# Expert tiles with remainders sorted by size in the last seven, in a fused Macaron block

**Profile.** One profiled execution on the slowest core, in us unless ns is written; L12 is line 12 of the kernel. 1 busy time (PEld: TensorE's weight loads), 2 busy tenths in 40 slices (PEclk: granted clock), 3 DMA queues, 4 the chain that ended last, 5 costly groups with the idle time before them and its releaser, 6 DMA issues.

```text
span 421.0 us, 8666 instructions
## 1 busy us (share of the span) xinstructions
PE 383.9 (91%) x3068; PEld 350.8 (83%) x3068; DVE 309.9 (74%) x475; ACT 262.1 (62%) x508; POOL 259.9 (62%) x190
## 2 busy tenths in 40 slices
PE   8978999995898989999999899999998989999894
PEld 7978989995764467899998789999888979998894
DVE  3744445552799799999999999999969845545361
ACT  3314334330497999999999999999545324334230
POOL 7045766653001009999999999999950055666643
PEclk9699999999799999999999999999999899999998
DMA  6928593211300269543544445445246411121210
GB/s 215 339 50 256 109 403 90 46 33 33 100 0 4 54 146 19 177 134 126 156 156 128 128 151 159 127 130 160 76 129 272 104 34 33 40 51 35 53 32 25
DMA packets 42731, 47.48 MB, mean 113 GB/s; under 512 B 13313, under 2 KB 34370, under 8 KB 42178
## 3 DMA queue, kind: packets, MB, share of 16 engines
q1 hardware_dynamic: 37634, 39.72, 32.5%
q0 software_dynamic: 2944, 6.13, 6.1%
q10 hardware_dynamic: 2112, 1.08, 1.2%
HBM read 37.38 MB, written 9.54 MB: 111 GB/s over the span
## 4 chain that ended last, share of the span: by engine, by line
ACT 28%; PE 21%; DVE 16%; POOL 4%; issue 4%; DMA 1%; POOLq 0%; DVEq 0%; ACTq 0%
ACT phase L1057 12%; ACT phase L1067 10%; PE psum L667 9%; DVE phase L973 8%; PE psum L679 4%; POOL w_sb L892 4%; DVE xc L1294 4%; PE psum L1190 2%; PE psum L335 1%; PE psum L655 1%; PE psum L603 1%; ACT dt L927 1%; DVE xc L1290 1%; PE psum L1158 1%; DVE stats L270 1%
## 5 line engine op out<-in xcount | busy, mean ns | idle before, releaser
L892 POOL TENSOR_TENSOR w_sb<-phase,w_sb 128x1024 f32<-128x1024 f32 x62 | 144.6, 2376 | 0.0
L973 DVE TENSOR_TENSOR_SCAN phase<-phase,psum 128x1024 f32<-128x1024 f32 x64 | 142.1, 2272 | 3.0 <-PE psum L1140 2.2
L667 PE MATMUL psum<-phase 128*128 128x128 f32 x736 | 91.3, 276 | 3.4 <-issue 2.1
L667 PEld LDWEIGHTS psum<-phase 128*128 128x128 f32 x736 | 86.5, 192 | 4.6 <-issue 2.4
L373 POOL DMA_INDIRECT phase<-token_rows,token_row x46 | 47.4, 1031 | 56.2 <-DVE token_row L475 26.3
L1057 ACT ACTIVATE phase<-dtxT,B_cols 128x256 f32<-128x256 f32 x192 | 80.5, 517 | 0.2
L1158 PE MATMUL psum<-ident,w_sb 128*128 128x128 f32 x512 | 67.5, 276 | 3.3 <-DVE silu_z L966 0.9
L1067 ACT ACTIVATE phase<-dt,neg_A 128x1024 f32<-128x1024 f32 x64 | 70.4, 1159 | 0.0
L1158 PEld LDWEIGHTS psum<-ident,w_sb 128*128 128x128 f32 x512 | 56.5, 141 | 8.7 <-POOL w_sb L892 6.9
L496 DVE TENSOR_TENSOR phase<-phase,psum 128x512 f32<-128x512 f32 x46 | 31.5, 685 | 41.8 <-PE psum L667 16.8
L1131 PE MATMUL psum<-ident,phase 128*128 128x128 f32 x384 | 55.6, 276 | 1.6 <-DVE phase L973 0.6
(11 more groups left out here) (180 smaller groups left out, 400.6 us busy)
## 6 DMA issues: line engine op xcount, KB each, us to landing
w_sb<-c_rows SPq DMA_DIRECT2D x32, 512.0 KB, 3.9
w_sb<-ffn_w SPq DMA_DIRECT2D x16, 512.0 KB, 7.0
B_diag<-dt SPq DMA_DIRECT2D x4, 1024.0 KB
phase<-B_diag SPq DMA_DIRECT2D x32, 128.0 KB, 3.9
w_sb<-ffn_w SPq DMA_DIRECT2D x8, 256.0 KB, 7.4
token_rows<-x_tok SPq DMA_DIRECT2D x4, 264.0 KB, 4.9
token_rows<-x_tok ACTq DMA_DIRECT2D x4, 264.0 KB, 6.0
x_tok<-attn_x SPq DMA_DIRECT2D x4, 256.0 KB, 4.3
```

What stands on the lines that cost most here:

```text
L667: last = nc.tensor.matmul(psum[:, 2 * k + part, c * P:(c + 1) * P], w1_tile[:, t % W1_RING, part * F + c * P:part * F + (c + 1) * P], xsT_ ...
L892: nc.gpsimd.tensor_tensor(hC[:, k % HC_RING, :], H[:, k % H_RING, :], C_sb[:, j % C_RING, :], ALU.mult).then_inc(M["hC_ready"], 1)
L973: nc.vector.tensor_tensor_scan(H[:, k % H_RING, :], dA[:, k % DECAY_RING, :], dBx_bank[k % SLOTS], 0.0, ALU.mult, ALU.add).then_inc(M["sca ...
```

**Timings so far.**

| | before |
| --- | --- |
| time, median of 3 | 423.56 us (422.55 to 425.32) |
| profiled execution, its own time | 422.78 us |
| span in the trace | 421.0 us |
| PE busy | 383.9 us (91%) |
| DVE busy | 309.9 us (74%) |
| ACT busy | 262.1 us (62%) |
| POOL busy | 259.9 us (62%) |
| granted TensorE clock, mean | 0.976 |

**Reference program.**

```python
def _L0_ffn_ref(hidden_states, router_w, router_b, w1, w2):     # hidden_states: (2, 1024, 128)
    x = hidden_states.reshape(-1, d)
    route = jax.nn.softmax(x @ router_w + router_b, axis=1)      # 8 experts
    max_prob = jnp.max(route, axis=1, keepdims=True)
    max_ind = jnp.argmax(route, axis=1)
    for e in range(num_experts):
        a, g = jnp.split(x @ w1[e], 2, axis=1)                   # w1[e]: 128 x 1024
        y = jax.nn.silu(a) * g @ w2[e]                           # w2[e]: 512 x 128
        out = jnp.where((max_ind == e)[:, None], y, out)
    return (out * max_prob).reshape(b, s, d)

x = x + 0.5 * ffn(layernorm(x)); x = x + mamba(layernorm(x)); x = x + 0.5 * ffn(layernorm(x))
```

**Patch.** The number of tiles stays 23. An expert's whole tiles (its count divided by 128, rounded down) come first, in order of the experts; the remainders of all eight experts follow, the largest first, each in a tile of its own. Tiles 0 to 15 have 128 rows, tiles 16 to 22 have 112, 96, ... 16 rows, and gather, normalise, transpose, matmuls, gate and scatter work on these rows. To rank the remainders, VectorE does a chain of further operations on 8 and 8x8 elements; a token's slot is the sum of a place (two operations of it on GpSimd) and a lift for tokens in a remainder. The expert of each tile needs four further operations on 23x8 elements, placed behind the row numbers of the first 16 tiles. In the first stage the zeros for B_diag, 4 DMAs of 1 MB, are issued when the last gather has landed.

```diff
@@ -46,8 +46,13 @@
     LAG = 2
     EARLY_EXPERTS = 5
     FULL = N // P
-    BIG = float(1 << 30)
+    BIG = float(3 << 29)
     ds = bass.ds
+
+    def rows_of(t):
+        return P if t < FULL else P - (t - FULL + 1) * (P // E)
+
+    assert N % P == 0 and P % E == 0 and SLOT_TILES == FULL + E - 1
     assert D == P and NH == 2 and E == 8 and 2 * S == 32 and SLOT_TILES % 2 == 1
     with ExitStack() as ctx:
...
@@ -370,14 +386,22 @@
                     pool.wait_ge(f["token_row_ready"], 2)
                 if t >= XS_RING:
                     pool.wait_ge(f["ys_ready"], t - XS_RING + 1)
-                nc.gpsimd.indirect_dma_start(xs_sb[:, t % XS_RING, :], None, token_rows,
-                                             bass.IndirectOffsetOnAxis(ap=token_row[:, t:t + 1], axis=0)
+                n = rows_of(t)
+                nc.gpsimd.indirect_dma_start(xs_sb[0:n, t % XS_RING, :], None, token_rows,
+                                             bass.IndirectOffsetOnAxis(ap=token_row[0:n, t:t + 1], axis=0)
                                              ).then_inc(f["xs_loaded"][t % XS_RING], 16)
             def scatter(t):
                 pool.wait_ge(f["ys_ready"], t + 1)
-                nc.gpsimd.indirect_dma_start(into, bass.IndirectOffsetOnAxis(ap=token_row[:, t:t + 1], axis=0),
-                                             ys_sb[:, t % YS_RING, :], None).then_inc(f["ys_stored"][t % YS_RING], 16)
+                n = rows_of(t)
+                nc.gpsimd.indirect_dma_start(into, bass.IndirectOffsetOnAxis(ap=token_row[0:n, t:t + 1], axis=0),
+                                             ys_sb[0:n, t % YS_RING, :], None).then_inc(f["ys_stored"][t % YS_RING], 16)
+
+            place = slot_of[:, 0]
+            pool.wait_ge(f["place_asked"], 1)
+            pool_chain(pool, nc.gpsimd.tensor_tensor(place, place, minus_first[:].unsqueeze(2).broadcast_to([P, E, NT]),
+                                                     ALU.subtract))
+            nc.gpsimd.tensor_tensor(place, place, chosen[:], ALU.mult).then_inc(f["place_ready"], 1)
             pool.wait_ge(f["row_stored"], 16 * NG)
             pool.wait_ge(f["token_row_ready"], 1)
@@ -422,16 +446,33 @@
             chain(dve, nc.vector.tensor_tensor_scan(upto_tile[:], scan_keep[:].rearrange("p e j -> p (e j)"),
                                                     of_tile, 0.0, ALU.mult, ALU.add))
             counts = upto_tile[:].rearrange("p (e j) -> p e j", e=E)[:, :, NT - 1]
-            chain(dve, nc.vector.tensor_scalar(expert_rows[:], counts, (P - 1) / 2.0, BIG, ALU.add, ALU.add))
-            nc.vector.tensor_tensor(upto_tile[:], upto_tile[:], before_less_tile, ALU.add)
-            chain(dve, nc.vector.tensor_tensor_scan(past_row[:], expert_rows[:], minus_big[:], 0.0, ALU.add, ALU.add))
-            chain(dve, nc.vector.scalar_tensor_tensor(out=minus_first[:], in0=expert_rows[:], scalar=-BIG,
-                                                      in1=past_row[:], op0=ALU.add, op1=ALU.subtract))
-            chain(dve, nc.vector.tensor_tensor(slot_of[:], upto_tile[:].rearrange("p (e j) -> p e j", e=E),
-                                               minus_first[:].unsqueeze(2).broadcast_to([P, E, NT]), ALU.subtract))
-            chain(dve, nc.vector.tensor_tensor(slot_of[:], slot_of[:], chosen[:], ALU.mult))
+            per_expert = [P, E, NT]
+            to_pair = [P, E, E]
+            place, lift = slot_of[:, 0], slot_of[:, 1]
+
+            nc.vector.tensor_tensor(counts_less[:], counts, expert_eighth[:, 0, :], ALU.subtract)
+            chain(dve, nc.vector.tensor_scalar(expert_rows[:], counts, -(P - 1) / 2.0, BIG, ALU.add, ALU.add))
+            nc.vector.tensor_scalar(whole_rows[:], expert_rows[:], -BIG, None, ALU.add)
+            nc.vector.tensor_tensor(place.rearrange("p e j -> p (e j)"), upto_tile[:], before_less_tile, ALU.add)
+            nc.vector.tensor_tensor_scan(past_row[:], expert_rows[:], minus_big[:], 0.0, ALU.add, ALU.add)
+
+            chain(dve, nc.vector.scalar_tensor_tensor(out=rest_key[:], in0=expert_rows[:], scalar=-BIG,
+                                                      in1=counts_less[:], op0=ALU.add, op1=ALU.subtract))
+            nc.vector.tensor_tensor(in_rest[:], place, whole_rows[:].unsqueeze(2).broadcast_to(per_expert), ALU.is_ge)
+            nc.vector.tensor_tensor(minus_first[:], whole_rows[:], past_row[:], ALU.subtract
+                                    ).then_inc(f["place_asked"], 1)
+            nc.vector.tensor_scalar(rest_base[:], past_row[:], past_row[:, E - 1:E], -1.0, ALU.subtract, ALU.mult)
+            chain(dve, nc.vector.tensor_tensor(smaller_key[:], rest_key[:].unsqueeze(1).broadcast_to(to_pair),
+                                               rest_key[:].unsqueeze(2).broadcast_to(to_pair), ALU.is_lt))
+            nc.vector.tensor_tensor(in_rest[:], in_rest[:], chosen[:], ALU.mult)
+            chain(dve, nc.vector.tensor_reduce(rest_rank[:], smaller_key[:], AX.X, ALU.add))
+            chain(dve, nc.vector.scalar_tensor_tensor(out=rest_step[:], in0=rest_rank[:], scalar=float(P),
+                                                      in1=rest_base[:], op0=ALU.mult, op1=ALU.add))
+            chain(dve, nc.vector.tensor_tensor(lift, in_rest[:], rest_step[:].unsqueeze(2).broadcast_to(per_expert),
+                                               ALU.mult))
+            dve.wait_ge(f["place_ready"], 1)
             with nc.allow_low_precision(reason="a slot is a whole number below 4096"):
-                chain(dve, nc.vector.tensor_reduce(slot[:], slot_of[:].rearrange("p e j -> p j e"), AX.X, ALU.add))
+                chain(dve, nc.vector.tensor_reduce(slot[:], slot_of[:].rearrange("p a e j -> p j (a e)"), AX.X, ALU.add))
             nc.vector.tensor_scalar(slot_parts_i[:, 0, :], slot[:], LOG_P, None, ALU.arith_shift_right)
             chain(dve, nc.vector.tensor_scalar(slot_parts_i[:, 1, :], slot[:], P - 1, None, ALU.bitwise_and))
             chain(dve, nc.vector.tensor_copy(slot_parts[:], slot_parts_i[:]))
@@ -452,10 +493,12 @@
                                         ALU.is_equal).then_inc(f["at_lane_ready"], 1)
             first, rest = slice(0, FULL), slice(FULL, SLOT_TILES)
             again = slice(0, SLOT_TILES - FULL)
-            past = past_row[:].unsqueeze(1).broadcast_to([P, SLOT_TILES, E])
-            chain(dve, nc.vector.tensor_tensor(tile_past[:], past,
-                                               tile_base[:].unsqueeze(2).broadcast_to([P, SLOT_TILES, E]), ALU.is_le))
-            chain(dve, nc.vector.tensor_reduce(tile_expert_f[:], tile_past[:], AX.X, ALU.add))
+            per_tile = [P, SLOT_TILES, E]
+            base_of_tile = tile_base[:].unsqueeze(2).broadcast_to(per_tile)
+            nc.vector.tensor_tensor(tile_past[:], past_row[:].unsqueeze(1).broadcast_to(per_tile), base_of_tile, ALU.is_le)
+            nc.vector.tensor_tensor(rest_base[:], rest_step[:], past_row[:], ALU.add)
+            chain(dve, nc.vector.scalar_tensor_tensor(out=rest_weight[:], in0=rest_key[:], scalar=0.0,
+                                                      in1=expert_less[:], op0=ALU.is_lt, op1=ALU.mult))
             dve.wait_ge(f["info_psum"], 1)
             own = psum[:, 7, 0:2 * SLOT_TILES].rearrange("p (a t) -> p a t", a=2)
             head = psum[:, 6, 0:2 * SLOT_TILES].rearrange("p (a t) -> p a t", a=2)
@@ -467,6 +510,12 @@
                                     ).then_inc(f["token_row_ready"], 1)
             nc.vector.tensor_tensor(all_row[:], own_row[:], lent_row[:], ALU.add)
+            chain(dve, nc.vector.tensor_tensor(tile_rest[:], rest_base[:].unsqueeze(1).broadcast_to(per_tile),
+                                               base_of_tile, ALU.is_equal))
+            chain(dve, nc.vector.tensor_tensor(tile_rest[:], tile_rest[:],
+                                               rest_weight[:].unsqueeze(1).broadcast_to(per_tile), ALU.mult))
+            chain(dve, nc.vector.tensor_tensor(tile_past[:], tile_past[:], tile_rest[:], ALU.add))
+            chain(dve, nc.vector.tensor_reduce(tile_expert_f[:], tile_past[:], AX.X, ALU.add))
             nc.vector.tensor_copy(tile_expert[:, first], tile_expert_f[:, first])
             nc.vector.tensor_scalar(beyond[:], tile_expert_f[:, rest], float(E), None, ALU.is_equal)
             chain(dve, nc.vector.tensor_scalar(stand_in[:], tile_expert_f[:, again], -float(E), None, ALU.add))
@@ -488,13 +537,13 @@
             def gate(t):
-                k = t % 2
+                k, width = t % 2, FC * rows_of(t)
                 dve.wait_ge(f["gate_ready"], t + 1)
                 dve.wait_ge(f["h_g"], t + 1)
                 if t >= U_RING:
                     dve.wait_ge(f["ys_psum"], t - U_RING + 1)
-                nc.vector.tensor_tensor(u_sb[:, t % U_RING, :], gate_sb[:, k, :], psum[:, 2 * k + 1, :],
-                                        ALU.mult).then_inc(f["u_ready"], 1)
```

(51 more changed lines are left out.)

**Estimate beforehand.** TensorE was taken to set the pace in the expert loops, a tile every 2.79 us, with serial vector work ahead. The sum +2.1 - 2.3, about nothing, gave 423.4 us, range 420.0 to 426.8.

**Effect.** Slower: a run takes 0.66% more time than it did.

The changed kernel takes 428.82 us in the median of 21 runs; beside it on the same chip the kernel before took 424.82 us. The ratio is 1.0066, with a 95% interval of 1.0033 to 1.0098, which is 2.8 us more (1.4 to 4.2). The two medians lie further apart, by 4.0 us, because the ratio leaves out the nine executions of the changed kernel of 430.87 to 445.97 us, whose mean granted clock was 0.930 to 0.971. The profiled execution took 425.62 us, with a span of 423.8 us against 421.0 us.

A forecast was written before the change was run, and what follows sets the result against it.

The forecast's parts named there:

- a loss of 2.1 us ahead of the loops: Longer serial VectorE work from counts to slots: some 1.3 us paid in the second stage, some 0.8 us in the first.
- 0.3 us by the zeros: First loop: moving the zeros may take 0.3 us of stalls out.
- the gain at the ends of the loops: Last scatters with 16 and 32 rows: 1.0 us less per loop with landing, 2.0 us for both.
- as forecast (1.3 us): VectorE, counts to slots: about six more dependent operations and a last reduction of double width add 1.3 us.
- The first stage did not pay 0.8 us: First stage, where the stored rows may arrive last: the longer VectorE work was to cost some 0.8 us.
- a risk of some 2 us: TensorE during the vector work: longer gaps may cost clock and add some 2 us; no separate chance given.
- The step that small tiles leave TensorE's pace unchanged: Expert loops: 16 passes stay at 1.95 us with fewer columns, so 23 tiles keep their 2.79 us pace.
- the rival of a quicker loop: Last seven tiles: fewer columns run quicker, up to 9 us back per loop, 412 us; faster by over 1%: chance 0.16.

The follow-up runs named there:

- the ten further fillings: 24 in place of 14 filling matmuls (result unused) on TensorE behind the second stage's counts; in the changed kernel with 128 rows in every tile: 1.0058.

**Why the prediction was wrong.**

It forecast no change, 423.4 us: a loss of 2.1 us ahead of the loops against a gain of 2.3 us, 2.0 us of it at the ends of the loops and 0.3 us by the zeros that the kernel writes for a later layer. The loss came and the gain did not: the kernel became 0.66% slower (0.33% to 0.98%), 2.8 us. **The step that failed is the gain at the ends of the loops; and two costs were put at nothing, the clock behind the longer chain and the pace of tiles with 64 and fewer rows.** The range ended at 426.8 us; the median was 428.82 us, 5.4 us above the forecast. Of these, 2.8 us are the change; 1.3 us are the kernel before itself, which took 424.82 us here and 423.56 us where the forecast started from; and 1.2 us are the long executions that the ratio leaves out.

**The main cause shown is the longer chain of dependent operations on VectorE between the expert counts and the slots.** In the trace it is 1.29 us longer (3.16 against 1.87 us), as forecast (1.3 us). Six dependent operations of 8 elements, put alone into the kernel before, made it slower by 0.62% (0.38% to 0.87%), 2.6 us. That is as much as the whole change cost on the first chip. On the chip where the chain was timed the whole change cost 1.36% (0.85% to 1.87%), so there about half of it is left for the small tiles and the rest. The part of the chain that lies on the path in the second stage is 1.0 to 1.1 us without a fall of the clock (12.8 to 12.9 us from the counts to the first hidden product, against 11.8 us), and not 1.3 us.

**The first stage did not pay 0.8 us.** From the counts to the first hidden product it went from 13.3 to 13.5 us. The first gather there waits for the stored rows, as the trace names it: "DMA token_rows<-x_tok". The chain's own time is hidden by that transfer: of the nine kernels profiled with the longer chain, seven took 13.2 to 13.5 us. The other two took 13.8 and 14.1 us, and in both the clock had fallen in this stretch, behind 1.98 and 2.10 us of idle time of TensorE; that the fall made the difference is not shown.

**The clock was named as a risk of some 2 us and left out of the sum.** It belonged in it. The chain left TensorE idle for 2.12 us in place of 0.53 us in the second stage; from 337.7 to 341.0 us the granted clock then stood at 0.50 of full speed (1.2 GHz), the following matmuls took 2.71 us in place of 1.60 us, and the stretch from the counts to the first hidden product came to 14.05 us. The fall does not always come: of six profiled kernels that kept the idle gap beside their 14 fillings in the second stage, four had it behind the counts and two did not; of three with 24 fillings none had it. With the chain alone, filling brought the loss from 0.62% to 0.35%, with intervals that overlap (0.38% to 0.87% and 0.12% to 0.58%). The Trainium skill, TensorE: Matmul & The Clock Gate, section "What's actually happening", says that the gate watches activity on a window that runs free of the kernel, so the same kernel can meet it in another phase; the traces agree, in that the same gap of 2.12 us was followed by a fall in one kernel (337.7 us) and by none in another.

**The gain of 2.0 us at the ends did not come.** It was estimated from the 0.96 us that a scatter of 128 rows takes to issue. With 16 rows it takes 0.85 us; most of the time does not depend on the rows. The last scatter still began behind the one before it (418.88 us, its data ready at 418.31 us), and from the end of its issue to the end of the span it took 4.1 us, against 4.0 us. From the last product to the end of the span it took 5.86 us, against 5.74 us. At the end of the first loop, from the last product to TensorE's next matmul, it was 5.9 us against 6.1 us: 0.2 us came where 1.0 us was forecast.

**The step that small tiles leave TensorE's pace unchanged held for the passes and failed for the tile.** 16 passes take 1.9 us with 48 to 128 columns, as the router's score passes with 8 columns had said, so the rival of a quicker loop fell as well. (Its price was also added up wrong: 9 us in each of two loops would give about 405 us and not 412 us.) But tiles with 64 and fewer rows have periods of 2.94 to 3.04 us from transpose to transpose where 128 rows have 2.79 us. Summed over the last tiles (2.86, 3.03, 2.98 and 2.94 us against four times 2.79 us, 0.65 us) and the tail (8.84 against 8.60 us, 0.24 us) that is 0.9 us per loop, 1.8 us in both, and the same in all traces with such tiles (8.83 to 8.85 us from the last transpose to the end of the last product, against 8.60 us). With at least 80 rows in each tile the period was 2.7 us and the stretch 8.1 us. So it is the step to 64 and fewer that costs, about 0.1 us at each change between those matmuls and full ones: behind a transpose of 64 rows the next product starts after 0.20 us in place of 0.11 us. The Trainium skill, TensorEngine Tiling (Array Packing), section "Key Properties", states that a change of the tiling mode drains TensorE; that matches these extra tenths, but that such a mode was switched here is inferred from the sizes.

How much of the 1.8 us shows in the total is open. The second loop as a whole took 71.7 us against 71.6 us, as other idle stretches in it happened to be shorter. With 128 rows in every tile, and nothing else undone, the kernel measured 1.0087 times the kernel before (1.0055 to 1.0120), no less than the changed kernel on its own chip. But with 128 rows in every tile and the ten further fillings it measured 1.0058 (1.0037 to 1.0079), against 1.0136 (1.0085 to 1.0187) of the changed kernel beside it. The two edits together give back about 0.8%; the filling gave 0.27% in the kernel with the chain alone, so an estimate of 0.5%, some 2 us, is left for the small tiles.

**The zeros** were given 0.3 us. With them in their old place the kernel measured 1.0137 (1.0089 to 1.0184), the changed kernel on another chip 1.0136; no effect of theirs could be told from the spread of the first loop.

Open: the costs on the path add up to 2.9 us without a fall of the clock (1.1 us of chain and 1.8 us of small tiles) and to 4.0 us with one, and 2.8 us (1.4 to 4.2) were measured. The sum fits, but the profiled pair, with a fall, lies 2.8 us apart only because 1.5 us came off in stretches that the change hardly touches. How the loss divides rests on the traces for the tiles and on a timed run for the chain. In the first loop of three of the eight kernels of the experiments TensorE lost 2.1 to 2.8 us within one or two of tiles 16 to 19, mostly without a named cause, and the clock fell; none of the three profiled kernels without the sort of the remainders had this. And long times came only with small tiles: of the 39 timed executions of kernels with tiles of 64 and fewer rows 15 took over 431 us, of the 58 of the other altered kernels and the 71 of the kernel before none. No run shows why.

**What to carry to other kernels.**

Dependent small operations between two matmul stages can cost twice: their own time, unless a transfer outlasts them, and the clock that TensorE may lose behind the wait, even where their own time is hidden. So try to let the filling grow with the chain. Making a tile smaller than full pays only if the engine that sets the pace has a cost per row there; here 16 passes took 1.9 us with 32 columns as with 128, and an indirect scatter 0.85 us for 16 rows against 0.96 us for 128. If tiles must be of different sizes, it is worth a trial to keep them above 64 rows. And a total that moves by under 1% is judged only beside its own unchanged kernel on the same chip: one kernel here measured 1.0066 on one chip and 1.0136 on another.

**What was new about the hardware.**

Float32 matmuls with full 128x128 weights took nearly the same time whatever moved: 16 passes took 1.79 us to the next group with 128 columns and 1.81 us with 48 and with 8, about 112 ns a pass. At a change between those and a transpose or product with 64 or fewer rows or columns of weights the next group started about 0.1 us late, while tiles of 80 rows had no such cost and a period of 2.69 us, below the 2.79 us of 128. Behind an idle time of 2.0 to 2.1 us, with the full clock just before it, the granted clock fell to its lower level in six of eight cases. The issue of an indirect DMA fell by only 0.11 us as its rows fell from 128 to 16.
